# Binary experts: mixing products of 48 rows on two row halves, twice the stacking transfers

**Profile.** One profiled execution on the slowest core, in us unless ns is written; L12 is line 12 of the kernel. 1 busy time (PEld: TensorE's weight loads), 2 busy tenths in 40 slices (PEclk: granted clock), 3 DMA queues, 4 the chain that ended last, 5 costly groups with the idle time before them and its releaser, 6 DMA issues. The chain is left out here.

```text
span 1434.4 us, 26412 instructions
## 1 busy us (share of the span) xinstructions
PE 1038.9 (72%) x10513; PEld 576.1 (40%) x10513; DVE 958.3 (67%) x2122; ACT 489.2 (34%) x907; POOL 242.1 (17%) x302
## 2 busy tenths in 40 slices
PE   5975899999999999995899969662000219868870
PEld 3322454555455455454633344340000005458750
DVE  1787578888888899965978844682000019688977
ACT  2201454554344343343566621210000004532224
POOL 0004410010000100001300000037777710000000
PEclk9997899999999999997799979855555558879995
DMA  6001100000000000001265200120011100000001
GB/s 213 0 1 73 60 2 2 2 2 2 2 2 2 2 2 2 2 2 52 57 141 115 59 19 1 49 14 8 9 9 8 8 2 2 2 1 1 1 2 30
DMA packets 42447, 34.54 MB, mean 24 GB/s; under 512 B 25411, under 2 KB 40003, under 8 KB 41300
## 3 DMA queue, kind: packets, MB, share of 16 engines
q1 hardware_dynamic: 37204, 31.18, 8.7%
q0 software_dynamic: 5120, 1.65, 1.6%
HBM read 14.66 MB, written 4.94 MB: 14 GB/s over the span
## 5 line engine op out<-in xcount | busy, mean ns | idle before, releaser
L1189 DVE CUSTOM_DVE_ANT_0 ps<-ps,arena 128x512 f32<-128x512 f32 (+3 forms) x384 | 209.1, 595 | 58.3 <-PE ps L929 57.9
L1115 ACT ACTIVATE arena<-ps 128x512 f32<-128x512 f32 (+1 forms) x320 | 160.4, 553 | 240.7 <-PE ps L954 240.4
L2089 DVE TENSOR_TENSOR arena<-arena,ps 128x4096 bf16<-128x4096 bf16 (+1 forms) x18 | 79.4, 4485 | 205.7 <-remote 205.7
L943 PE MATMUL ps<-arena 32*128 32x256 f32 (+1 forms) x1280 | 186.9, 399 | 6.1 <-ACT arena L1115 3.5
L929 PE MATMUL ps<-arena 32*128 32x512 f32 (+3 forms) x768 | 174.6, 555 | 13.2 <-DVE arena L1189 10.8
L1932 POOL DMA_INDIRECT arena<-node_table,arena x160 | 151.7, 948 | 55.6 <-issue 48.5
L943 PEld LDWEIGHTS ps<-arena 32*128 32x128 f32 x1280 | 109.3, 190 | 72.3 <-issue 42.7
L870 POOL TENSOR_SCALAR_AFFINE_SELECT arena<-arena 128x512 f32<-128x512 f32 x64 | 39.1, 635 | 452.1 <-ACT arena L1115 452.1
L1942 PE MATMUL ps<-arena 128*64 128x66 bf16 x576 | 23.6, 218 | 124.4 <-issue 117.8
L989 PE MATMUL ps<-arena 128*32 128x256 f32 (+1 forms) x1280 | 98.5, 380 | 5.8 <-POOL arena L870 4.9
L1542 DVE TENSOR_SCALAR arena<-ps 128x704 bf16<-128x704 f32 x96 | 85.2, 890 | 22.4 <-PE ps L1452 21.5
(11 more groups left out here) (311 smaller groups left out, 1817.9 us busy)
## 6 DMA issues: line engine op xcount, KB each, us to landing
arena<-arena SPq DMA_DIRECT2D x60, 176.0 KB, 4.4
arena<-in_L_tok_d_gamma_batched SPq DMA_DIRECT2D x4, 1024.0 KB, 8.1
arena<-node_table,arena POOLq DMA_INDIRECT x160
arena<-arena SPq DMA_DIRECT2D x24, 88.0 KB, 2.2
xT<-in_L_ffn_edge_index SPq DMA_DIRECT2D x2, 1024.0 KB, 8.0
out_h<-h SPq DMA_DIRECT2D x3, 352.0 KB, 3.0
arena<-in_x SPq DMA_DIRECT2D x4, 256.0 KB, 7.8
edge_keys<-arena SPq DMA_DIRECT2D x1, 1024.0 KB, 3.9
```

Of the source, the lines that this page charges most:

```text
L943: pe.matmul(to[0:r, hd % 2, at:at + wd], ku[d, P * j:P * j + r], qu[d, lo:lo + wd], start=(at == 0), stop=False, skip_group_check=True)
L1115: made = act.activation(to[:, x, 0:at + wd], src[:, x, 0:at + wd], ACT.Exp, scale=unit)
L1189: reduced = dve.tensor_tensor_reduce(tile, tile, distance[:, first:first + wd], 1.0, most if lo > 0 else -3e38, ALU.add, ALU.max, most)
L2089: last = dve.tensor_tensor(onehot[b % 2][:, :, lo:lo + width], digits[:, at:at + CB].rearrange("p (e o) -> p e o", o=1).broadcast_to([P, C ...
```

**Timings so far.**

- median of 3 runs: 1440.87 us
- lowest, highest: 1436.0, 1466.78 us
- the profiled execution, its time: 1436.3 us
- the profiled execution, its span: 1434.4 us
- busy: TensorE, VectorE, ScalarE, GpSimd: 72%, 67%, 34%, 17% of the span
- products of the turn and mixing stages: from 687 to 827 us of the span
- granted TensorE clock, 712.6 to 827 us: 1.00
- share of the DMA engines, 720 to 760 us: 0.78
- share of the DMA engines, 760 to 800 us: 0.57

**Computes.**

```python
def _L0_ffn_ref(x, weight, proj_w, proj_b, scale):
    xh = jnp.transpose(x, (1, 0, 2))
    gate = jax.nn.sigmoid(jnp.einsum('hbi,ei->hbe', xh, proj_w) + proj_b)
    gate = bin_gate(gate)                          # (x > 0.5)
    w = jnp.einsum('hbe,heio->hbio', gate, weight)
    xb = bin_active(xh)                            # sign
    wb = bin_active(w)                             # sign
    y = jnp.einsum('hbi,hbio->hbo', xb, wb)
    y = y * scale
    return jnp.transpose(y, (1, 0, 2))
...
    h = h + _L0_ffn_ref(_layernorm(h, axis=-1), ...)
```

**Change tried.** A group's 96 rows (part, input, expert) are laid out in two halves of 48: rows 0 to 47 hold inputs 0 and 1 of the group in their three parts, rows 64 to 111 hold inputs 2 and 3. The product f of a step contracts the half f only, 48 rows instead of 96. The tables `wl` (whose clear is half as large), `wf` and `wsplit` follow. The stacking transfers are of 16 partitions instead of 32, 24 instead of 12 for each load; SyncE issues the 16 of the first two parts, GpSimd the 8 of the third. The weight is loaded with 16 transfers instead of 12.

```diff
--- before.py
+++ after.py
@@ -1328,10 +1328,13 @@
     an = [ar.take(P, IN * E, BF16) for _ in range(NAN)]
     sg = ar.take(P, NT * D, BF16)
     gate = ar.take(P, NT * E, BF16)
-    stack = [ar.take(96, NG * 2 * CH, BF16).rearrange("p (g t) -> p g t", g=NG) for _ in range(2)]
-    wf = ar.take(96, NG * OUT)
-    wsplit = [ar.take(96, NG * OUT, BF16) for _ in range(3)]
-    wl = ar.take(96, NG * 2 * P, BF16)
+
+
+    SPAN, PARTS = 48, 3
+    stack = [ar.take(D + SPAN, NG * 2 * CH, BF16).rearrange("p (g t) -> p g t", g=NG) for _ in range(2)]
+    wf = ar.take(P, NG * OUT)
+    wsplit = [ar.take(P, NG * OUT, BF16) for _ in range(PARTS)]
+    wl = ar.take(D + SPAN, NG * P, BF16)
     sgn = [ar.take(P, 2 * CH, BF16).rearrange("p (n t) -> p n t", n=2) for _ in range(NS)]
     total = [ar.take(P, CH, BF16) for _ in range(2)]
     pair_sum, pair_sum_big = ar.take(P, D, BF16), ar.take(P, D, BF16)
@@ -1341,12 +1344,16 @@
     loaded, w_in, wstep, w_placed = sem("c_loaded"), sem("c_w_in"), sem("c_wstep"), sem("c_w_placed")
     logits, gates, signs, made, turned, kept = (sem("c_" + s) for s in ("logits", "gates", "signs", "made", "turned", "kept"))
     stacked, first_stacked, mixed = [sem(f"c_stacked_{i}") for i in range(2)], sem("c_first_stacked"), sem("c_mixed")
+    thirds, first_third = [sem(f"c_thirds_{i}") for i in range(2)], sem("c_first_third")
     sign_act, sign_dve, summed, collected, whole, sum_kept = (
         sem("c_" + s) for s in ("sign_act", "sign_dve", "summed", "collected", "whole", "sum_kept"))
     sg3 = sg.rearrange("p (k d) -> p k d", d=D)
     g3 = gate.rearrange("p (k e) -> p k e", e=E)
-    wl4 = wl.rearrange("p (g f i o) -> p g f i o", g=NG, f=2, i=2)
+    wl3 = wl.rearrange("p (g i o) -> p g i o", g=NG, i=2)
     LOGITS_AT = (6, 7, 5)
+
+    def row_of(part, i):
+        return D * (i // 2) + 16 * part + E * (i % 2)
 
     def loads(sp):
         sp.dma_start(pw[0:D], a["L0_ffn_proj_w"]).then_inc(loaded, 16)
@@ -1355,9 +1362,9 @@
             sp.dma_start(sc[D * half:D * half + D], a["L0_ffn_scale"].rearrange("a b o -> o (a b)")).then_inc(loaded, 16)
         sp.dma_start(pair_sum, c["pair_sum"]).then_inc(loaded, 16)
         src = a["L0_ffn_weight"].rearrange("o e (g i) d -> i e (o g) d", i=4)
-        for s in range(3):
+        for s in range(PARTS + 1):
             for i in range(4):
-                at = 32 * s + E * i
+                at = row_of(s, i)
                 sp.dma_start(wf[at:at + E].rearrange("p (g d) -> p g d", g=NG), src[i]).then_inc(w_in, 16)
 
     def ones_row(pool):
@@ -1368,9 +1375,11 @@
     def wait_stacked(eng, ck):
 
         if ck == 0:
-            eng.wait_ge(first_stacked, 192)
+            eng.wait_ge(first_stacked, 256)
+            eng.wait_ge(first_third, 128)
         else:
-            eng.wait_ge(stacked[ck // 2 % 2], 192 * (ck // 4 + 1))
+            eng.wait_ge(stacked[ck // 2 % 2], 256 * (ck // 4 + 1))
+            eng.wait_ge(thirds[ck // 2 % 2], 128 * (ck // 4 + 1))
 
     def wait_signed(eng, n):
         eng.wait_ge(sign_dve if n % 2 else sign_act, n // 2 + 1)
@@ -1379,37 +1388,44 @@
 
         half = D * (ck // NCH % 2)
         return slice(half, half + D)
+
+
+
+    LOADS = [(0, 0, CH), (0, CH, 2 * CH)] + [(double, 0, 2 * CH) for double in range(1, NCK // 2)]
+
+    def can_load(eng, double, end):
+        eng.wait_ge(kept, (2 * CH * double + end + P - 1) // P)
+        if double >= 2:
+            eng.wait_ge(mixed, 2 * PR * (double - 1))
+
+    def stack_move(double, at, end, part, f, r):
+        row, src, first = D * f + 16 * part, 32 * r + 16 * f, 2 * CH * double
+        return (stack[double % 2].rearrange("p (q r) t -> p q r t", r=4)[row:row + 16, :, r, at:end],
+                aT[src:src + 16, :, first + at:first + end])
 
     with nc.Block() as block:
         @block.sync
         def _(sp):
             sp.wait_ge(wstep, 6)
-            for s in range(3):
+            for s in range(PARTS):
                 for i in range(4):
-                    at = 32 * s + E * i
-                    sp.dma_start(wl4[at:at + E, :, i // 2, i % 2, :],
+                    at = row_of(s, i)
+                    sp.dma_start(wl3[at:at + E, :, i % 2, :],
                                  wsplit[s][at:at + E].rearrange("p (g o) -> p g o", g=NG)).then_inc(w_placed, 16)
 
-            def load(double, lo, hi):
-                first = 2 * CH * double
-                sp.wait_ge(kept, (first + hi + P - 1) // P)
-                if double >= 2:
-                    sp.wait_ge(mixed, 2 * PR * (double - 1))
-                for s in range(3):
-                    for r in range(4):
-                        sp.dma_start(stack[double % 2].rearrange("p (q r) t -> p q r t", r=4)[32 * s:32 * s + 32, :, r, lo:hi],
-                                     aT[32 * r:32 * r + 32, :, first + lo:first + hi]).then_inc(first_stacked if hi == CH else stacked[double % 2], 16)
-
-            load(0, 0, CH)
-            load(0, CH, 2 * CH)
-            for double in range(1, NCK // 2):
-                load(double, 0, 2 * CH)
+            for double, lo, hi in LOADS:
+                can_load(sp, double, hi)
+                for s in (0, 1):
+                    for f in range(2):
+                        for r in range(4):
+                            to, take = stack_move(double, lo, hi, s, f, r)
+                            sp.dma_start(to, take).then_inc(first_stacked if hi == CH else stacked[double % 2], 16)
 
         @block.gpsimd
         def _(pool):
             pool.memset(wl, 0.0).then_inc(wstep, 1)
             hi, mid, lo = wsplit
-            pool.wait_ge(w_in, 192)
+            pool.wait_ge(w_in, 256)
             pool.tensor_copy(hi, wf).then_inc(wstep, 1)
             pool.wait_ge(wstep, 2)
             pool.tensor_tensor(wf, wf, hi, ALU.subtract).then_inc(wstep, 1)
@@ -1419,6 +1435,13 @@
             pool.tensor_tensor(wf, wf, mid, ALU.subtract).then_inc(wstep, 1)
             pool.wait_ge(wstep, 5)
             pool.tensor_copy(lo, wf).then_inc(wstep, 1)
+
+            for double, at, end in LOADS:
+                can_load(pool, double, end)
+                for f in range(2):
+                    for r in range(4):
+                        to, take = stack_move(double, at, end, 2, f, r)
+                        pool.dma_start(to, take).then_inc(first_third if end == CH else thirds[double % 2], 16)
 
         @block.tensor
         def _(pe):
@@ -1449,8 +1472,9 @@
                     wait_signed(pe, n - 3)
                 at = CH * (ck % 2)
                 for f in range(2):
-                    last = pe.matmul(ps[:, 2 * (n % 3) + f, 0:CH], wl[:, P * (2 * g + f):P * (2 * g + f) + P],
-                                     stack[ck // 2 % 2][:, g, at:at + CH], start=True, stop=True)
+                    r = slice(D * f, D * f + SPAN)
+                    last = pe.matmul(ps[:, 2 * (n % 3) + f, 0:CH], wl[r, P * g:P * g + P],
+                                     stack[ck // 2 % 2][r, g, at:at + CH], start=True, stop=True)
                 last.then_inc(mixed, 1)
 
             def add(n):
```

**Estimate beforehand.** A TensorE and VectorE ring was taken to pace the binary experts' mixing, TensorE slightly longer; 10 us gained, 6 us lost and a little from the first chunks made some 6 us faster: 1434 us, 1423 to 1446 in 8 of 10 cases.

**After the run.** Change in run time: +0.89%.

| | before | after |
|---|---|---|
| median of 23 runs each | 1438.09 us | 1450.88 us |
| ratio of after to before | | 1.0089, 95% interval 1.0066 to 1.0111 |
| profiled execution: time, span | 1436.3, 1434.4 us | 1450.64, 1448.8 us |
| the block: from GpSimd's clear of `wl` to its first clear of the next block | 681.13 to 827.08, 145.95 us | 676.02 to 838.68, 162.66 us |
| first mixing product | 712.81 us | 711.90 us |

The kernel became 0.9% slower, 12.8 us by the medians. Medians here are of all runs, while each ratio leaves out runs over 1.5% longer than the fastest of the same kernel. In the two profiled executions the changed block alone is 16.7 us longer. The block starts 5 us earlier in the second, and the norm ahead of it 6 us earlier, where nothing had been changed yet; so lengths within the block are compared, not places.

The account below looks back on a forecast made before the run.

Parts of the forecast that it names:

- The products (10 to 12 us gained): Mixing in the binary experts: overlapping products on separate row halves leave 12 us gained over twelve chunks, 10 for the last ten.
- A pass (two steps of mixing) of 0.93 us with VectorE as the limit: Binary experts' mixing: a pass falls from 1.13 us to about 0.93 us, VectorE replacing TensorE as the limit.
- the 0.20 us a pass: Mixing stage: gain on each of 96 passes, 19 us before VectorE's keeps are taken off.
- VectorE also keeps each chunk's result (0.58 us): Mixing stage: VectorE's twelve keeps, 7 us in all, were hidden in its slack and come into sight.
- The late start of the third chunk (8 us for 12 more issues by SyncE, less 2): Three successive loads at the start: 12 more SyncE issues cost 8 us, less about 2 us from a smaller clear.
- Later, 16 issues take 11 us and landing a few more ... just enough: Later stacking loads: SyncE's issues plus landing fit within the some 16 us that a double chunk is mixed for.
- The way to the other side that the prediction named: Stacking loads: a double chunk arrives in 20 us, six loads each stall TensorE, its clock falls: 1452 us; no separate chance given.

**Why the prediction was wrong.**

The prediction was 1434 us, 1423 to 1446, some 6 us faster than the 1440.9 us that three runs had given; over 23 runs the kernel before has 1438.1 us. The change measured 1450.9 us, 12.8 us slower. The main cause: each stacking transfer spans 16 partitions instead of 32, and with equally full DMA engines the loads then move 118 GB/s instead of 207. A load arrives 20.7 us after its buffer is free, a double chunk (704 rows) is mixed in 16.5 us, so TensorE waits, and after the waits it runs at 1.2 GHz for a while. With the 12 old transfers of 32 partitions put back and the products left as changed, the kernel took 1428.3 us, 0.7% faster than before. With the 24 transfers and both issuers kept, and only their shape changed to 32 partitions and half of the groups, the block of the binary experts (from its first clear to the next block's) took 138.6 us instead of 162.7 us.

- **The products (10 to 12 us gained): right.** A pass (two steps of mixing) of 0.93 us with VectorE as the limit was forecast; four of its signs in a row take 3.81 us, and a chunk fell from 9.1 or 9.3 us to 8.1 or 8.4 us. That is about 1 us on each of twelve chunks. It is less than the 0.20 us a pass would give, since VectorE also keeps each chunk's result (0.58 us), as foreseen. With the old transfers put back the whole kernel gained 10 us.
- **The late start of the third chunk (8 us for 12 more issues by SyncE, less 2): near in size, in part by luck.** The third chunk could start 59.0 us after the block's beginning (676.0 to 735.0) instead of 50.8 us (681.1 to 732.0): 8.2 us late, where 6 were forecast. With the same 24 transfers and issuers but 32 partitions each it could start 53.3 us after (686.3 to 739.6), 2.4 us late: the other 5.7 us came with the shape of the transfers, not with their number.
- **"Later, 16 issues take 11 us and landing a few more ... just enough": the step that failed.** It sized a load by what SyncE needs to issue it, and took for granted that half a transfer takes the DMA engines half as long. The old loads moved 207 GB/s with the engines full (share 1.02), a sign that their transport and not the issue alone set the pace; nothing in the sum asked what sets that rate. In place of 11 us, SyncE's 16 issues for the last load took 15.45 us (from 796.08 us); with transfers of 32 partitions they took 12.01 us (from 788.93 us). Landing took 6.0 us (SyncE) and 6.7 us (GpSimd) by the median of all, and 9.7 us while a load was in full flow, against 4.4 us for transfers twice as large.
- **The way to the other side that the prediction named** (a double chunk arrives in 20 us, each load stalls TensorE, the clock falls, 1452 us) is what happened, in nearly that size: the last double chunk arrived 20.7 us after its buffer was free. Five of the seven loads came late. It was called the strongest, but the range ended at 1446 us and left it out.

Where the time went, against the run with the old transfers put back: from first product to last join 104.9 us there (713.28 to 818.18) and 125.5 us here (711.90 to 837.43), 20.6 us more. 11.4 us are the four waits for later transfers (5.38 + 1.27 + 0.71 + 4.07), and the other 9.2 us are put down to the lower clock: a chunk takes 11.7 us at it instead of 8.1 us, in the third and fourth chunks above all. Before took 113.0 us between the same points: 8.1 us that the products gained, against 20.6 us lost, is the 12.5 us by which the stage grew. Another 4.2 us come ahead of it, from the block's start to the first product (31.7 and 35.9 us), with 5.71 us of waiting for the first transfers.

That it is the partitions and not the number or the queue is shown twice for the loads and the block. With the changed products and the same 24 transfers and issuers, but 32 partitions each, the loads ran at 217 to 234 GB/s and the block took 138.6 instead of 162.7 us. The whole kernel gained less by it: it took 1440.1 us, 10.7 us less than the change, but 11.9 us more than with the 12 old transfers. A clear that only this kernel has costs it 5.2 us ahead of the block; most of the rest lies behind the block and is open. With all 24 small transfers in SyncE's queue alone they ran at 115 GB/s, as in two queues, and the kernel took 1469.8 us.

Why 16 partitions are slower, no run shows by itself. The Trainium skill, page "SBUF — State Buffer", section "Door 1: The DMA port swizzle", says that the rate of a transfer depends on how many of SBUF's 16 DMA ports its partitions reach, at 27.2 GB/s each: 4 ports and about 109 GB/s for partitions 0 to 15, 8 ports and about 218 GB/s for 0 to 31. The measured 115 to 118 GB/s and 207 GB/s lie close to both; that transfers of 16 partitions over other rows (those of the kernel with products of 96 rows) ran at 130 to 134 and some of the larger ones at 234 may mean that neighbours in flight use more than one transfer's ports; that was not tried.

Open: how much of the loss the clock would take alone. The products of 96 rows, as before, with 24 transfers of 32 partitions have fast loads (205 GB/s and more) and still took 1.0105 of before (1.0034 to 1.0176), no less than the same products with 24 transfers of 16 partitions (1.0106). The traces of its long executions have one wait of about 3 us for the first chunk and a low clock after it. So with products of 96 rows the shape of the transfers is not shown to cost time; with three runs that compare, none of them traced, this sets no size.

**What to carry to other kernels.**

Before a transfer is split, ask which way: cut along the free dimension it kept its rate here (205 GB/s and more), cut along the partitions it fell from 207 to 118 GB/s though the DMA engines showed as full in both (shares 1.02 and 1.10). A DMA share near 1 says that the engines are occupied, not that they move what they could; read GB/s beside it, and size a load by its bytes at the rate of its shape, then by its issues. And when a faster engine leaves a load only a few us of slack, a miss costs twice, as here: 11.4 us of waits, and some 9 us at the lower clock behind them.

**What the runs showed of the hardware that was not expected.**

The clock's fall can outlast its cause by far. With products of 96 rows and 24 transfers of 32 partitions, after a wait of 2.9 us, TensorE showed 8.00 of 8.00 us busy in every stretch of 8 us from 724 to 852 us at a granted clock of 0.50 (1.2 GHz). The clock came back only at 901 us, 188 us after its fall; a chunk took 16.4 us. In a second execution of that kernel it stayed at 0.50 past the end of the stage. With the same products and 24 transfers of 16 partitions it came back after 75 us, and in the change its low stretches lasted 3 to 34 us. What ends such a stretch, no run shows.

A clear of 16 partitions by GpSimd (9.63 us for two) held up two VectorE instructions of 16 and 17 columns, 3.30 and 2.23 us instead of 0.17 and 0.18 us; each ended when the clear beside it did, while other VectorE instructions beside it kept their length.
